# Attention's score strips: one ring of seven banks, values at the end of the slot, maxima six slots ahead

## The diff under test

- Seven banks form one ring for key strips, query strips, preparations and turned maxima. Each takes the next bank in the order in which TensorE issues them, and waits until the one before on that bank has been read.
- The values' matmuls move from between a slot's two pairs of strips to the slot's end. They belong to the slot one back instead of two.
- The query strips run six slots ahead of the key strips instead of eight. A unit's maxima are turned after slot 2 of the unit before, instead of after slot 0.
- On the DMA queue the shift goes out behind the stores of the rows and of the turned adjacency. The high parts of queries and keys are stored as soon as they are there, ahead of the low part.
- Layer norm's statistics run one graph further ahead, and the mask is closed in two halves. Some of the start's clearing moves to GpSimd or later.

```diff
+BANKS = 7
+AHEAD_BY = 6
...
+def scored_at(it, kt):
+
+    u, group = divmod(NT * it + kt + AHEAD_BY, NT)
+    return (u, group) if 0 <= u < UNITS else None
+
+
+def turned_at(it, kt):
+
+    return it + 1 if kt == 2 and 0 <= it + 1 < UNITS else None
...
 def rotation():
...
     for it in range(FIRST, UNITS):
+        prepares = first_of(it) is not None or second_of(it) is not None
         for kt in range(NT):
-            if 0 <= it + 2 < UNITS:
-                for hh in range(GH):
-                    at["scores", it + 2, kt * GH + hh] = n % 3
+            scored = scored_at(it, kt)
+            for even in range(0, GH, 2):
+                for hh in (even, even + 1) if it >= 0 else ():
+                    at["keys", it, kt * GH + hh] = n % BANKS
                     n += 1
-            prepares = first_of(it) is not None or second_of(it) is not None
-            if 0 <= it + 1 < UNITS if kt == 0 else prepares:
-                at["work", it, kt] = n % 3
+                for hh in (even, even + 1) if scored else ():
+                    at["scores", scored[0], scored[1] * GH + hh] = n % BANKS
+                    n += 1
+            if kt > 0 and prepares:
+                at["work", it, kt] = n % BANKS
                 n += 1
-    at["kind"] = n % 3
+            if turned_at(it, kt) is not None:
+                at["max", turned_at(it, kt)] = n % BANKS
+                n += 1
+    at["kind"] = n % BANKS
...
-        s1 = [pb(f"s1_{k}", [P, N], F32) for k in range(3)]
-        s2 = [pb(f"s2_{k}", [P, N], F32) for k in range(GH)]
+        ps = [pb(f"ps{k}", [P, N], F32) for k in range(BANKS)]
...
                 def store_parts(b):
                     for side, order in enumerate(((0, 0, 1), (0, 1, 0))):
+                        sp.wait_ge(hi_ready, 2 * b + side + 1)
+                        for n in range(3):
+                            if order[n] == 0:
+                                sp.dma_start(qk_d[b, side, n].rearrange("d h n -> (d h) n"), parts[:, b % 2, side, 0].bitcast(F32)).then_inc(parts_out[b % 2], 16)
                         sp.wait_ge(parts_ready, 2 * b + side + 1)
-                        for n, part in enumerate(order):
-                            sp.dma_start(qk_d[b, side, n].rearrange("d h n -> (d h) n"), parts[:, b % 2, side, part].bitcast(F32)).then_inc(parts_out[b % 2], 16)
+                        sp.dma_start(qk_d[b, side, order.index(1)].rearrange("d h n -> (d h) n"), parts[:, b % 2, side, 1].bitcast(F32)).then_inc(parts_out[b % 2], 16)
...
                     if 0 <= it + 3 < UNITS:
                         load_unit(it + 3)
-                    if 0 <= it + 1 < UNITS:
-                        shift(it + 1)
                     if it >= 1:
                         store_ctx(it - 1)
                     if first_of(it) is not None:
                         store_rows(first_of(it))
+                    if 0 <= it + 1 < UNITS:
+                        shift(it + 1)
                     if second_of(it) is not None:
                         store_parts(second_of(it))
...
                 norm(0)
+                norm(1)
+                for k in range(2, AHEAD):
+                    nc.gpsimd.memset(ks[k][:].bitcast(F32), 1.0).then_inc(late_ones, 1)
                 load_pack(0)
...
                 for b in range(B):
-                    if b > 0:
-                        norm(b)
                     if b >= 2:
                         mask(b)
+                    if b >= 1 and b + 1 < B:
+                        norm(b + 1)
...
             @block.scalar
...
                     for kt in range(NT):
-                        if it >= 0:
-                            exps(it, kt, 0)
-                            exps(it, kt, 1)
                         if kt == 1 and it >= 1:
                             result(it - 1)
                         if it >= 0:
-                            exps(it, kt, 2)
-                            exps(it, kt, 3)
...
+                            for hh in range(GH):
+                                exps(it, kt, hh)
...
+                        if second_of(it) is not None:
+                            b = second_of(it)
+                            if kt in (0, 3):
+                                closed(b, kt // 3)
                             else:
-                                turned_x(b, ps)
...
+                                high(b, kt - 1, bank["work", it, kt])
+                        if turned_at(it, kt) is not None:
+                            negated(turned_at(it, kt))
...
             @block.tensor
...
                 def by_key(u, kt, hh):
-                    m, k = TILES * u + kt * GH + hh, u % AHEAD
-                    if (kt, hh) == (0, 0):
+                    m, k = kt * GH + hh, u % AHEAD
+                    if m == 0:
                         pe.wait_ge(shift_in[k], 32 * (u // AHEAD + 1))
-                    if m >= GH:
-                        pe.wait_ge(exp_done, m - 3)
-                    nc.tensor.matmul(s2[hh][:], strip(ks[k], hh, SCORE + 1, slice(kt * P, (kt + 1) * P)), strip(qs[k], hh, SCORE + 1, slice(0, N)), start=True, stop=False)
+                        pe.wait_ge(nm_ready, 2 * (u // GROUPS + 1))
+                    at = bank["keys", u, m]
+                    nc.tensor.matmul(take(at)[:], strip(ks[k], hh, SCORE + 1, slice(kt * P, (kt + 1) * P)), strip(qs[k], hh, SCORE + 1, slice(0, N)), start=True, stop=False)
+                    free[at] = (exp_done, TILES * u + m + 1)
...
                     for kt in range(NT):
-                        now, then = it >= 0, 0 <= it + 2 < UNITS
+                        scored = scored_at(it, kt)
                         for even in range(0, GH, 2):
...
-                            if even == 0 and NT * it + kt >= 2:
-                                values(*divmod(NT * it + kt - 2, NT))
-                        if kt == 0:
-                            if 0 <= it + 1 < UNITS:
-                                maxima_turned(it + 1, bank["work", it, 0])
-                        elif first_of(it) is not None:
+                        if kt > 0 and first_of(it) is not None:
                             b, at = first_of(it), bank["work", it, kt]
                             adj_turned(b, kt - 1, at) if kt < 3 else x_turned(b, at)
-                        elif second_of(it) is not None:
+                        if kt > 0 and second_of(it) is not None:
                             b, at = second_of(it), bank["work", it, kt]
                             project(b, kt - 1, at) if kt < 3 else project_v(b, at)
-                values(UNITS - 1, 2)
-                values(UNITS - 1, 3)
+                        if turned_at(it, kt) is not None:
+                            maxima_turned(turned_at(it, kt), bank["max", turned_at(it, kt)])
+                        if NT * it + kt >= 1:
+                            values(*divmod(NT * it + kt - 1, NT))
+                values(UNITS - 1, NT - 1)
```

More of the change, by code:

```diff
@@ L463, in exps @@
                         act.wait_ge(pv_done, NT * (u - 1) + kt + 1)
-                    nc.scalar.activation(pt[:, m], s2[hh][:], ACT.Exp).then_inc(exp_done, 1)
+                    nc.scalar.activation(pt[:, m], ps[bank["keys", u, m]][:], ACT.Exp).then_inc(exp_done, 1)
                 def result(u):
@@ L475, in negated, with turned_adj @@
                         act.wait_ge(shift_in[(u - 2) % AHEAD], 32 * ((u - 2) // AHEAD + 1))
-                    nc.scalar.activation(nmx[:, u % 2], ps[0:TILES, 0:P], ACT.Copy, scale=-1.0).then_inc(nmx_ready, 1)
-                def turned_adj(b, g, ps):
+                    nc.scalar.activation(nmx[:, u % 2], ps[bank["max", u]][0:TILES, 0:P], ACT.Copy, scale=-1.0).then_inc(nmx_ready, 1)
+                def turned_adj(b, g, at):
                     act.wait_ge(adjT_ps, 2 * b + g + 1)
@@ L494, in turned_x, with high @@
                         act.wait_ge(v_ps, b - 1)
-                    nc.scalar.copy(xT[:, b % 2], ps[:]).then_inc(xT_sb, 1)
-                def high(b, side, ps):
+                    nc.scalar.copy(xT[:, b % 2], ps[at][:]).then_inc(xT_sb, 1)
+                def high(b, side, at):
                     act.wait_ge(qk_ps, 2 * b + side + 1)
@@ L516, in _ @@
                         if it >= 0:
[L517 to L533 removed]
+                            for hh in range(GH):
+                                exps(it, kt, hh)
+                        if first_of(it) is not None:
+                            b = first_of(it)
+                            if kt in (1, 2):
+                                turned_adj(b, kt - 1, bank["work", it, kt])
+                            if kt == 3:
+                                turned_x(b, bank["work", it, kt])
+                        if second_of(it) is not None:
+                            b = second_of(it)
+                            if kt in (0, 3):
+                                closed(b, kt // 3)
+                            else:
+                                high(b, kt - 1, bank["work", it, kt])
```

(96 more changed lines are left out.)

24 lines of the change are left out of this document (10 added, 14 removed).

## The computation

```python
allowed = (adj > 0) | (jnp.swapaxes(adj, 1, 2) > 0) | eye
qkv = x @ Wqkv.T + bqkv
q, k, v = heads(...)                     # 8 heads of 16
scores = jnp.einsum('bhqd,bhkd->bhqk', q * scale, k)
scores = jnp.where(allowed[:, None], scores, -jnp.inf)
attn = jax.nn.softmax(scores, axis=-1)
ctx = jnp.einsum('bhqk,bhkd->bhqd', attn, v)
```

## The kernel as it stood

| | before |
|---|---|
| median of 3 runs | 1942.18 us (1936.16 to 1946.84) |
| profiled execution | 1944.47 us, span 1942.7 us |
| TensorE busy | 1404.0 us (72%) |
| VectorE busy | 1242.7 us (64%) |
| ScalarE busy | 977.1 us (50%) |
| GpSimd busy | 1044.1 us (54%) |
| DMA | 302.41 MB, mean 156 GB/s |

### Its profile

The page is one execution under the profiler, slowest core; times in us unless marked ns, Lnnn a source line. Parts: engine busy times, 40 slices in busy tenths (PEclk is TensorE's granted clock), DMA queues, the critical chain, the costliest instruction groups (busy, mean ns, idle before and its releaser), DMA issues. The chain is left out here.

```text
span 1942.7 us, 30592 instructions
## 1 busy us (share of the span) xinstructions
PE 1404.0 (72%) x7617; PEld 813.0 (42%) x7629; DVE 1242.7 (64%) x4490; ACT 977.1 (50%) x1829; POOL 1044.1 (54%) x1007
## 2 busy tenths in 40 slices
PE   3899999999996677767417777246666519999940
PEld 1343434434332344434215555123443317777730
DVE  5777777777770377777626766357566517777747
ACT  2376777777663344434206555234344207777730
POOL 5767567676501336565634777513464634666640
PEclk7699999999997788877759999766566659999975
DMA  7666667766623133221135655254251245666639
GB/s 214 203 191 191 192 202 232 219 210 199 180 67 110 46 95 99 89 77 44 60 110 186 203 188 190 87 163 121 92 169 39 78 176 187 231 228 231 232 103 294
DMA packets 214191, 302.41 MB, mean 156 GB/s; under 512 B 23984, under 2 KB 132528, under 8 KB 209072
## 3 DMA queue, kind: packets, MB, share of 16 engines
q1 hardware_dynamic: 190000, 244.55, 41.0%
q0 software_dynamic: 24064, 56.47, 8.7%
HBM read 186.52 MB, written 114.15 MB: 155 GB/s over the span
## 5 line engine op out<-in xcount | busy, mean ns | idle before, releaser
L1488 POOL DMA_INDIRECT y_d<-e_ys,e_goal x312 | 330.8, 1060 | 207.0 <-DVE e_ys L1556 123.2
L549 DVE CUSTOM_DVE_ANT_0 a_junk<-a_s,a_nm 128x512 bf16<-128x512 f32 x512 | 333.8, 686 | 145.0 <-PE a_s L653 144.5
L464 ACT ACTIVATE a_pt<-a_s 128x512 f32<-128x512 f32 x512 | 277.1, 596 | 158.4 <-PE a_s L674 157.8
L1540 DVE TENSOR_TENSOR e_h_low<-e_h_full,e_h_high 128x512 fp32r<-128x512 f32 x234 | 162.4, 694 | 72.8 <-ACT e_h_full L1596 72.8
L1595 ACT ACTIVATE e_h_high<-e_ps_h,e_pack 128x512 fp32r<-128x512 f32 x234 | 163.2, 698 | 85.1 <-PE e_ps_h L1632 85.1
L653 PE MATMUL a_s<-a_ks,a_qs 48*128 48x512 f32 x512 | 191.7, 580 | 9.1 <-DVE a_parts L568 3.1
L828 POOL DMA_INDIRECT xs_d<-f_xo,f_rslot_i x128 | 123.4, 964 | 81.5 <-DVE f_rslot_i L932 41.5
L1596 ACT ACTIVATE e_h_full<-e_ps_h,e_pack 128x512 f32<-128x512 f32 x234 | 163.8, 700 | 0.0
L828 POOL DMA_INDIRECT xs_d<-g_xo,g_rslot_i x128 | 123.7, 966 | 48.6 <-issue 44.9
L684 PE MATMUL a_ps_c<-a_pt,a_va 128*32 128x512 f32 x1024 | 136.5, 605 | 0.0
L674 PE MATMUL a_s<-a_nm,a_eye_less 64*128 64x512 bf16 x512 | 131.1, 391 | 0.9
(11 more groups left out here) (305 smaller groups left out, 3210.3 us busy)
## 6 DMA issues: line engine op xcount, KB each, us to landing
e_pack<-split_d SPq DMA_DIRECT2D x39, 1026.5 KB, 5.5
qk_d<-a_parts SPq DMA_DIRECT2D x96, 256.0 KB, 3.0
e_xs<-xs_d SPq DMA_DIRECT2D x78, 260.0 KB, 4.5
e_pack<-split_d SPq DMA_DIRECT2D x39, 513.5 KB, 3.8
a_adj_i<-adj SPq DMA_DIRECT2D x16, 1024.0 KB, 9.3
a_qs<-qk_d SPq DMA_DIRECT2D x64, 192.0 KB, 4.1
a_ks<-qk_d SPq DMA_DIRECT2D x64, 192.0 KB, 5.0
adjT_d<-a_adjT SPq DMA_DIRECT2D x16, 512.0 KB, 8.2
```

The costliest lines, as they stand in the source:

```text
L464: nc.scalar.activation(pt[:, m], s2[hh][:], ACT.Exp).then_inc(exp_done, 1)
L549: nc.vector.tensor_tensor_reduce(out=junk[:, n % 4], in0=s1[bank["scores", u, j]][:], in1=mask_of(u // GROUPS)[:, qt], scale=1.0, scalar=- ...
L1488: g.indirect_dma_start(y_d, bass.IndirectOffsetOnAxis(goal[:, h, t:t + 1], 0), ys[:, h, t], None).then_inc(y_out[h], 16)
L1540: v.tensor_tensor(h_low[:, h, f], h_full[:, h, f], h_high[:, h, f].bitcast(F32), ALU.subtract).then_inc(low_sb, 1)
```

## On the chip

Change in run time: +1.6%.

The changed kernel took 1971.91 us (median of four runs, 1966.02 to 1975.61) beside 1940.55 us for the kernel before (now of four runs): a ratio of 1.0156, 95% interval 1.0115 to 1.0198. It is slower by some 31 us, clear of the noise though under 2%.

The account below looks back on a forecast made before the run. The prediction took attention, with TensorE working without real gaps, to bound the stretch; 1942 - 15 (bank waits, net of exponentials) - 4 (start) = 1923 us, range 1890 to 1965; faster 0.52, same 0.18, slower 0.30.

Parts of the forecast that it names:

- these waits: Query strips' weight loads in attention idle 17.4 us in 300, 16.8 for VectorE's maxima; the ring removes most.
- The wait for exponentials: Second pair's last query strip wants the first key strip's bank at 1.5 us, free at 1.8; some 0.3 us per slot.
- the 30 us from which the sum started: Query strips' weight loads waiting for VectorE's maxima over 32 attention units of 17.0 us; 15 us of it left as gain.
- The start: Ahead of the first key strip: two slots fewer of query strips and the shorter preparation give some 4 us more.
- The strongest way to slower: Shift row behind the turned adjacency's store: TensorE waiting 3 us in each of 16 units adds 48 us, 1971 us.
- the adjacency load has drained by then: Likeliest case for the shift on the DMA queue: the load starts earlier in the unit too, so the wait is small.

## Review

### Why the prediction was wrong

The prediction gave 1923 us, faster; the kernel took 1971.91 us, slower by 1.56%.

**The main cause.** The change has two costs, and the first hides the second. First, with the two pairs of strips adjacent, TensorE comes to the banks of the query, key and value projections before VectorE has released them: 39.6 us of idle, 38.9 of them between the first and the last key strip. In the kernel before, the values' 1.0 us between the pairs had covered this: put back there in the changed kernel, they took the 39.6 us to 0.7. And moving the values to the slot's end there, and nothing else, made it slower by 1.44%, with 35.2 us of the same idle in that stretch, where it had none. Second, the row with the negated maxima (the shift) is made two slots later and goes out behind the adjacency's load and store: 20.2 us of idle for it, 8.1 of them behind the first key strip. These 8.1 became 28.2 us when the first wait alone was taken away, by letting VectorE read those banks ahead of its next maximum. Taking one cost away gained 0.45 points of the ratio (banks read first; within the noise) or 1.07 points (eight slots ahead, the shift early); taking both away gained 2.40, and the kernel was then 0.84% faster than before. The joint gain exceeds the sum of the two by 0.88 points, with an uncertainty of some 0.65 by the four intervals; the idle times show more plainly that one wait stood in front of the other. It is so in one direction only: with the shift early, the banks' idle stayed at 35.2 us.

**The step that failed** is the list of waits that two adjacent pairs of strips bring. The prediction named one, for the first pair's exponentials, and took the rest as settled: "The seven-bank ring takes away most of these waits, since a query strip then reuses a bank taken seven tiles earlier." For the preparations' banks its sum has no term, that is nothing, and the runs showed 38.9 us. For banks that hold query strips the sentence holds: idle weight loads of query strips released by VectorE's maxima fell from 39.2 us in the whole attention to 1.4. But the preparations take banks of the same ring, and distance in tiles says nothing of when their readers come. VectorE's program puts a maximum of the next slot ahead of the reading, so a bank written at 297.8 us was free at 302.3, while its next tile was due at about 301.5. The prediction priced the reader of key strips and left out the reader of the preparations. The trace of the kernel before had it to read: ahead of the first key strip, where neither key strips nor values stand between the pairs of query strips, its TensorE timeline (start, length, engine, operation, idle before) has

```profile
52.12 0.79 PE L653 MATMUL a_s<-a_ks,a_qs 48*128 48x512 f32 x2 [1.56 <-DVE a_parts L568]
...
57.21 0.80 PE L653 MATMUL a_s<-a_ks,a_qs 48*128 48x512 f32 x2 [1.56 <-DVE a_parts L568]
...
62.26 0.79 PE L653 MATMUL a_s<-a_ks,a_qs 48*128 48x512 f32 x2 [1.53 <-DVE a_va L575]
```

Three such waits in each of the 14 units that project behind the first key strip, 42 in all at 0.8 to 1.1 us each, are the larger part of the changed kernel's loss.

**The wait for exponentials** was foreseen rightly and sized wrongly. It was put at some 0.3 us per slot, partly hidden, leaving 15 of the 30 us that the maxima's banks cost. Measured, weight loads of query strips stood idle for exponentials 40.8 us in the changed kernel, against 39.2 us for maxima before: the one wait replaced the other whole. And the 30 us from which the sum started were idle time of weight loads, which overlap with matmuls: in the kernel before the matmuls themselves stood idle for maxima 0.2 us in the whole stretch, and TensorE was busy 99.6 us of every 100 from 100 to 500 us. With both new costs taken away, the stretch of key strips took 525.1 us instead of 528.7. So of the 15 us some 4 were there. Whether the ring or the place of the values gives these 4 is open, as no run has the ring alone.

**The start** was put at 4 us, together with the two slots fewer. The first key strip stood 7.6 us earlier in the changed kernel, and 14.9 us earlier with eight slots ahead. So the shorter preparation seems worth more than was said (no run has it alone), and the two slots fewer with the later shift took half of it back: at 67.3 us the first key strip had waited 12.1 us for its shift. The earlier start, 14.9 us beside 3.6 in the stretch, is most of what the kernel with both costs undone has gained.

**The strongest way to slower** named the late shift and 1971 us, and the total came out so by coincidence, not by that sum. It had 3 us in each of 16 units, 48 us in all; the changed kernel shows 20.2 - 12.1 = 8.1 us after the first strip, in six waits of 0.6 to 1.8 us. That "the adjacency load has drained by then" was nearly true while the banks' waits slowed the slots: in one unit the load was issued 4.6 us ahead of the shift and the wait was 1.3 us. With the banks read first, one unit had the load 1.8 us ahead and a wait of 7.1 us. Eleven of the twelve waits for the shift in that run ended 0.6 to 2.4 us after the load had landed, and within 1.1 us of the landing of the turned adjacency's store; which of the two the shift came in behind is not told apart. The prediction also took bank waits and the shift's wait as terms that add; the runs showed that they do not.

The Trainium skill, Perfetto Trace Analysis, Optimization Strategy, says that one and the same gap repeating on the engine that should be saturated can mean that there isn't enough room for the next tile. The trace agrees with the sign, 0.88, 1.08 and 0.79 us in 14 of the 16 projecting units, but not with the cure that the sentence suggests: the number of banks was the same in the run that lost these gaps, only their reader came earlier.

### What to carry to other kernels

Before putting short-lived and long-lived tiles into one ring of banks, write down for each tile when its last reader comes, with what that reader's engine does first, and not how many tiles away the bank's next use is. Work that seems to separate two parts of a loop may be what covers a release, so look in the trace for a place where it is missing, as at the start here. When two waits lie in series on one engine, take both away before judging either: with the shift late, the values between the pairs read as 1.2% worse, and with the shift in time as 0.9% better.

### What the runs showed of the hardware

A wait can cost more than its length, where TensorE's clock falls with it. In the run with the banks read first, the windows around the 7.11 us wait (length, TensorE's busy time with its count, its weight loads, VectorE, ScalarE, GpSimd, then the granted clock, DMA share, GB/s):

```profile
316.00:320.00 4.00, 3.80 (x28) 1.46 (x26) 3.29 (x9) 2.82 (x7) 3.82 (x1) 1.00 1.05 226
320.00:327.00 7.00, 0.10 (x2) 0.10 (x2) 1.34 (x1) 0.00 (x0) 6.34 (x10) 0.68 1.08 356
327.00:331.00 4.00, 4.00 (x20) 1.94 (x24) 1.83 (x5) 1.09 (x3) 3.92 (x2) 0.50 0.46 87
331.00:335.00 4.00, 4.00 (x24) 1.12 (x24) 1.93 (x7) 3.60 (x6) 3.91 (x3) 0.78 0.13 50
335.00:340.00 5.00, 5.00 (x30) 1.72 (x28) 3.65 (x12) 2.91 (x6) 4.71 (x2) 1.00 0.40 118
```

TensorE worked at 1.00 (2.4 GHz), stood idle, and resumed at 0.50 (1.2 GHz), back at 1.00 by 335 us. The Trainium skill, TensorE: Matmul & The Clock Gate, Part 1, states that the gate is closed by default and that activity opens it; these rows agree. The waits of 0.3 to 1.8 us in the changed kernel left the clock at 1.00 from 200 to 500 us. But the length of a wait does not settle it: one of 1.74 us, at 178.4 us in the same kernel, was followed by 0.50, and one of 1.84 us at 477.1 was not (the same columns, around the first):

```profile
166.00:172.00 6.00, 6.00 (x53) 2.64 (x52) 5.47 (x22) 4.66 (x9) 0.00 (x0) 1.00 1.05 267
...
180.00:184.00 4.00, 4.00 (x20) 1.04 (x17) 2.00 (x8) 3.16 (x6) 3.51 (x8) 0.50 0.01 3
...
187.00:190.00 3.00, 3.00 (x22) 0.97 (x20) 1.17 (x4) 1.74 (x3) 3.00 (x1) 1.00 0.03 5
```

With the values between the pairs at six slots, where single waits reached 6 us, the mean clock was 0.90 to 0.95 in the windows from 100 to 600 us, which adds to its time, by how much was not measured apart.
